# Feature stage of an image tower: the GpSimd half of a subtraction moves to VectorE, and TensorE may run one image ahead

### Which function is being tuned?

```python
IMAGES, TOKENS, DIM, HEADS, BANDS = 16, 512, 192, 12, 6   # of the kernel; a patch is 3 * 192 = 576 numbers

def _L0_tok_ref(xyz, freq_bands, W):          # the part in which the change acts
    b, c, n, d = xyz.shape
    xb = 2.0 * jnp.pi * xyz[..., None] * freq_bands
    feat = jnp.concatenate([jnp.sin(xb), jnp.cos(xb)], axis=-1)
    feat = feat.reshape(b, n, -1)
    return jnp.einsum('bnf,of->bno', feat, W)
...
    h = _L0_tok_ref(x, L0_tok_freq_bands, L0_tok_W)
    h = _layernorm(h + _L0_attn_ref(h, L0_attn_w_qkv, L0_attn_w_proj, L0_attn_b_proj), axis=-1)
    h = _layernorm(h + _L0_ffn_ref(h, L0_ffn_W1, L0_ffn_b1, L0_ffn_W2, L0_ffn_b2, L0_ffn_Wr1, L0_ffn_br1, L0_ffn_Wr2, L0_ffn_br2), axis=-1)
    return h
```

### What does the change do?

GpSimd's loop is removed. VectorE subtracts for both waves in one instruction, and one semaphore for each parity takes the place of two. The float16 tiles are exactly as wide as their band. TensorE's program for an image is a function; images 0 and 1 run without a wait for sums, and each later image waits for the sums of the image two before it, which used the same `acc`. The list `halved` holds all chunks of the band.

```diff
         turns = [work[:, i * WIDE:(i + 1) * WIDE] for i in range(2)]
         absturns = [work[:, (2 + i) * WIDE:(3 + i) * WIDE] for i in range(2)]
         waves = [work[:, (4 + 2 * i) * WIDE:(6 + 2 * i) * WIDE].rearrange("p (t n) -> p t n", t=2) for i in range(2)]
-        feat_h = [sb(f"feat_h{i}", [P, 2, WIDE], F16) for i in range(2)]
-        feat_l = [sb(f"feat_l{i}", [P, 2, WIDE], F16) for i in range(2)]
+        SPLIT = [(FULL + n) * TOKENS for n in range(2)]
+        feat_h = [sb(f"feat_h{i}", [P, 2, SPLIT[i]], F16) for i in range(2)]
+        feat_l = [sb(f"feat_l{i}", [P, 2, SPLIT[i]], F16) for i in range(2)]
         w_hl = sb("w_hl", [P, NCH, 2, DIM], F16)
         wabs = sb("wabs", [P, 1], F32)
         wmax = sb("wmax", [P, 1], F32)
         turns_ready = [sem(f"turns_ready{i}") for i in range(2)]
         waves_ready = [sem(f"waves_ready{i}") for i in range(2)]
         high_ready = [sem(f"high_ready{i}") for i in range(2)]
-        low_sin_ready = [sem(f"low_sin_ready{i}") for i in range(2)]
-        low_cos_ready = [sem(f"low_cos_ready{i}") for i in range(2)]
+        low_ready = [sem(f"low_ready{i}") for i in range(2)]
         feat_used = [sem(f"feat_used{i}") for i in range(2)]
         h_ready, h_out = sem("h_ready"), sem("h_out")
         UNITS = BANDS // 2
         def _(pool):
             pool.wait_ge(maxed, START + 1)
             nc.gpsimd.partition_all_reduce(wmax[:, :], wabs[:, :], P, RMAX).then_inc(w_max_ready, 1)
-            with pool.Fori(0, IMAGES) as i:
-                for b in range(BANDS):
-                    n, hi = b % 2, (FULL + b % 2) * TOKENS
-                    pool.wait_ge(high_ready[n], START + i * UNITS + (b // 2 + 1))
-                    pool.wait_ge(feat_used[n], START + i * UNITS + b // 2)
-                    nc.gpsimd.tensor_tensor(feat_l[n][:, 1, 0:hi], waves[n][:, 1, 0:hi], feat_h[n][:, 1, 0:hi],
-                                            ALU.subtract).then_inc(low_cos_ready[n], 1)
 
         @block.vector
         def _(dve):
                 nc.vector.tensor_scalar(whole[:, 0:hi], turns[n].bitcast(I32)[:, 0:hi], 0x7FFFFFFF, None,
                                         ALU.bitwise_and).then_inc(turns_ready[n], 1)
 
-            def low_sines(i, b):
-
-                n, hi = b % 2, (FULL + b % 2) * TOKENS
+            def lows(i, b):
+
+                n = b % 2
                 dve.wait_ge(high_ready[n], START + i * UNITS + (b // 2 + 1))
                 dve.wait_ge(feat_used[n], START + i * UNITS + b // 2)
-                nc.vector.tensor_tensor(feat_l[n][:, 0, 0:hi], waves[n][:, 0, 0:hi], feat_h[n][:, 0, 0:hi],
-                                        ALU.subtract).then_inc(low_sin_ready[n], 1)
+                nc.vector.tensor_tensor(feat_l[n][:, :, :], waves[n][:, :, 0:SPLIT[n]], feat_h[n][:, :, :],
+                                        ALU.subtract).then_inc(low_ready[n], 1)
 
             def tokens(i, a):
                 dve.wait_ge(feat_used[1], START + (i + 1) * UNITS)
                         angles(i, a, b + 1)
                     elif after:
                         angles(i + 1, 1 - a, 0)
-                    low_sines(i, b)
+                    lows(i, b)
                     if before and b == 1:
                         tokens(i - 1, 1 - a)
 
                 for b in range(BANDS):
                     n, hi = b % 2, (FULL + b % 2) * TOKENS
                     act.wait_ge(turns_ready[n], START + i * UNITS + (b // 2 + 1))
-                    act.wait_ge(low_sin_ready[n], START + i * UNITS + b // 2)
-                    act.wait_ge(low_cos_ready[n], START + i * UNITS + b // 2)
+                    act.wait_ge(low_ready[n], START + i * UNITS + b // 2)
                     nc.scalar.activation(waves[n][:, 0, 0:hi], turns[n][:, 0:hi], ACT.Sin,
                                          scale=TURN).then_inc(waves_ready[n], 1)
                     nc.scalar.activation(waves[n][:, 1, 0:hi], absturns[n][:, 0:hi], ACT.Sin, bias=quarter[:, 0:1],
                                          scale=-TURN).then_inc(waves_ready[n], 1)
                     act.wait_ge(waves_ready[n], START + i * (2 * UNITS) + (2 * (b // 2) + 2))
                     act.wait_ge(feat_used[n], START + i * UNITS + b // 2)
-                    nc.scalar.activation(feat_h[n][:, :, 0:hi], waves[n][:, :, 0:hi], ACT.Copy).then_inc(high_ready[n], 1)
+                    nc.scalar.activation(feat_h[n][:, :, :], waves[n][:, :, 0:SPLIT[n]], ACT.Copy).then_inc(high_ready[n], 1)
 
         @block.tensor
         def _(pe):
             pe.wait_ge(w_ready, START + 1)
-            with pe.Fori(0, IMAGES // 2) as pair:
+
+            def image(i, a):
+                for b in range(BANDS):
+                    n = b % 2
+                    chunks = [(2 * k + t, s, t) for k, (band, s) in enumerate(CHUNKS) if band == b for t in range(2)]
+                    halved = [(k, s, t) for k, s, t in chunks if (s + 1) * TOKENS <= SPLIT[n]]
+                    pe.wait_ge(high_ready[n], START + i * UNITS + (b // 2 + 1))
+                    for k, s, t in halved:
+                        for q in range(TB):
+                            block_of = feat_h[n][:, t, s * TOKENS + q * P:s * TOKENS + (q + 1) * P]
+                            nc.tensor.matmul(acc[a][:, q, 0:2 * DIM], block_of, w_hl[:, k, :, :].rearrange("p a d -> p (a d)"),
+                                             start=(k == 0), stop=False)
+                    pe.wait_ge(low_ready[n], START + i * UNITS + (b // 2 + 1))
+                    for k, s, t in halved:
+                        for q in range(TB):
+                            block_of = feat_l[n][:, t, s * TOKENS + q * P:s * TOKENS + (q + 1) * P]
+                            last = nc.tensor.matmul(acc[a][:, q, 0:DIM], block_of, w_hl[:, k, 0, :],
+                                                    start=False, stop=(b == BANDS - 1 and k == halved[-1][0]))
+                    last.then_inc(feat_used[n], 1)
+
+            image(0, 0)
+            image(1, 1)
+            with pe.Fori(0, IMAGES // 2 - 1) as pair:
                 for a in range(2):
-                    i = pair * 2 + a
-                    pe.wait_ge(h_ready, START + i)
-                    for b in range(BANDS):
-                        n = b % 2
-                        chunks = [(2 * k + t, s, t) for k, (band, s) in enumerate(CHUNKS) if band == b for t in range(2)]
-                        pe.wait_ge(high_ready[n], START + i * UNITS + (b // 2 + 1))
-                        for k, s, t in chunks:
-                            for q in range(TB):
-                                block_of = feat_h[n][:, t, s * TOKENS + q * P:s * TOKENS + (q + 1) * P]
-                                nc.tensor.matmul(acc[a][:, q, 0:2 * DIM], block_of, w_hl[:, k, :, :].rearrange("p a d -> p (a d)"),
-                                                 start=(k == 0), stop=False)
-                        pe.wait_ge(low_sin_ready[n], START + i * UNITS + (b // 2 + 1))
-                        pe.wait_ge(low_cos_ready[n], START + i * UNITS + (b // 2 + 1))
-                        for k, s, t in chunks:
-                            for q in range(TB):
-                                block_of = feat_l[n][:, t, s * TOKENS + q * P:s * TOKENS + (q + 1) * P]
-                                last = nc.tensor.matmul(acc[a][:, q, 0:DIM], block_of, w_hl[:, k, 0, :],
-                                                        start=False, stop=(k == NCH - 1))
-                        last.then_inc(feat_used[n], 1)
+                    pe.wait_ge(h_ready, START + pair * 2 + (a + 1))
+                    image(pair * 2 + (a + 2), a)
     return counters
```

### Where does the old version spend its time?

How to read it: one execution, slowest core, us unless ns; L and a number is a source line. 1 busy time by engine, 2 the same in 40 slices (tenths; PEclk the granted TensorE clock), 3 DMA queues, 4 the chain that set the end, 5 groups by cost and what they waited for, 6 DMA issues and landing times. The chain is left out here.

```text
span 5626.0 us, 198571 instructions
## 1 busy us (share of the span) xinstructions
PE 4651.3 (83%) x84786; PEld 3606.0 (64%) x84787; DVE 4007.4 (71%) x8485; ACT 3109.6 (55%) x4426; POOL 837.1 (15%) x394
## 2 busy tenths in 40 slices
PE   4667766766859999999999999999999469699960
PEld 3445544544428888888888888888888335477740
DVE  8889889886536777777777777777787644355545
ACT  4566666664335666665666666666665323277740
POOL 2444444443000000000000000000000013300027
PEclk9888888888879999999999999999999676699985
DMA  1000000000320000000000000000000222222223
GB/s 57 25 25 13 25 25 13 25 25 17 103 49 14 15 21 15 21 15 15 21 15 21 15 21 15 20 16 15 21 15 9 82 66 76 86 68 69 65 63 109
DMA packets 186921, 198.18 MB, mean 35 GB/s; under 512 B 86848, under 2 KB 167040, under 8 KB 183552
## 3 DMA queue, kind: packets, MB, share of 16 engines
q1 hardware_dynamic: 173824, 160.79, 9.6%
q0 software_dynamic: 12288, 25.18, 1.5%
HBM read 123.00 MB, written 62.91 MB: 33 GB/s over the span
## 5 line engine op out<-in xcount | busy, mean ns | idle before, releaser
L643 PE MATMUL y_ps<-k_sb,x_sb 128*12 128x256 f16 x58368 | 1705.6, 275 | 21.5 <-DVE x_sb L880 13.0
L643 PEld LDWEIGHTS y_ps<-k_sb,x_sb 128*12 128x12 bf16 x58368 | 1433.4, 88 | 209.9 <-issue 38.7
L257 PE MATMUL acc<-w_hl,feat_h 128*128 128x384 f16 x3456 | 642.0, 350 | 424.5 <-DVE h_sb L203 299.3
L762 ACT ACTIVATE y_sb<-y_ps 128x256 f32<-128x256 f32 x912 | 347.6, 381 | 920.9 <-PE y_ps L643 920.9
L257 PEld LDWEIGHTS acc<-w_hl,feat_h 128*128 128x128 f16 x3456 | 356.1, 104 | 685.6 <-issue 370.3
L150 POOL TENSOR_TENSOR feat_l<-work,feat_h 128x2048 f16<-128x2048 f32 x96 | 576.3, 6003 | 778.5 <-ACT feat_h L241 739.8
L771 ACT ACTIVATE k_new<-cos,k_bias 128x512 f32<-128x512 f32 x768 | 520.3, 682 | 166.5 <-PE cos L670 166.4
L653 PEld LDWEIGHTS turned_x<-rows_in,y_sb 128*128 128x128 f32 x3648 | 478.1, 191 | 118.9 <-issue 71.6
L911 DVE CUSTOM_DVE_ANT_0 plan<-plan,u_rows,v_last 128x512 f32<-128x512 f32 x768 | 535.2, 744 | 4.1
L653 PE MATMUL turned_x<-rows_in,y_sb 128*128 128x16 f32 x3648 | 527.0, 258 | 8.6 <-ACT y_sb L762 8.4
L241 ACT ACTIVATE feat_h<-work 128x4096 f16<-128x4096 f32 x96 | 388.2, 4044 | 201.5 <-PE acc L264 199.4
(11 more groups left out here) (253 smaller groups left out, 7286.5 us busy)
## 6 DMA issues: line engine op xcount, KB each, us to landing
xt<-in_x_dram SPq DMA_DIRECT2D x16, 1280.0 KB, 5.8
x_in_sb<-expert_rows SPq DMA_DIRECT2D x39, 384.0 KB, 3.2
expert_results<-y_sb SPq DMA_DIRECT2D x39, 384.0 KB, 2.5
q_left<-q_parts SPq DMA_DIRECT2D x192, 64.0 KB, 2.9
q_right<-q_parts SPq DMA_DIRECT2D x192, 64.0 KB, 2.9
v_parts<-v_sb SPq DMA_DIRECT2D x16, 408.0 KB, 2.4
v_in_sb<-v_parts SPq DMA_DIRECT2D x48, 136.0 KB, 3.3
h_tokens<-h_sb SPq DMA_DIRECT2D x16, 384.0 KB, 2.5
```

Of the source, the lines that this page charges most:

```text
L257: nc.tensor.matmul(acc[a][:, q, 0:2 * DIM], block_of, w_hl[:, k, :, :].rearrange("p a d -> p (a d)"), start=(k == 0), stop=False)
L643: last = nc.tensor.matmul(y[a][32 * c:32 * c + XW, :, :], high[:, j, XW * h:XW * (h + 1)], k_sb[s][:, h, :, at:at + P], start=(h == 0 and ...
```

### How long did it take before?

| what | before |
|---|---|
| median of 3 executions | 5643.05 us |
| the profiled execution's own time | 5627.77 us |
| its span | 5626.0 us |
| busy over the whole span: PE, DVE, ACT, POOL | 4651.3, 4007.4, 3109.6, 837.1 us |
| POOL, L150, whole run | 96 instructions, 576.3 us |
| PE idle ahead of L257, whole run | 424.5 us, 299.3 of it until `h_sb` of L203 |
| first and last `h_sb` (L203) start | 155.7 and 1389.1 us |

### What happened to the run time?

New time over old: 0.9484, so faster.

The kernel takes 5350.41 us after the change (median of 4 executions, 5347.17 to 5362.31), against 5643.73 us before (median of 4, 5639.24 to 5648.45). The ratio is 0.9484, 95% interval 0.9467 to 0.9501, so 293 us are gone. The forecast was 5355 us, within 5325 to 5390.

A forecast was written before the change was run, and what follows sets the result against it. VectorE's program was taken to bound the feature stage, stretched by GpSimd's subtraction and TensorE's wait for the sums. Gains of 259, 20 and some 9 us make 288: 5643 - 288 = 5355 us, range 5325 to 5390.

The forecast's parts named there:

- VectorE's steps return to their undisturbed lengths: Feature stage: without GpSimd subtracting, VectorE's first angle step, 6.48 us in two pieces, would take 1.6; even-band angles 4.9.
- An image takes about 64.7 us, bound by VectorE alone: Feature stage: two bands 20.7 us, an image 62 plus 2 for sums; ScalarE (50.7) and TensorE (57.0 or less) below.
- VectorE's own extra work fills its gap for ScalarE: Ahead of an odd band's remainder, VectorE waited 2.18 us for ScalarE; its own extra 2.1 us would fill that.
- The wait for the sums holds up ScalarE's buffers: At each image's start TensorE stands 19.97 us until the sums are written, holding buffers ScalarE needs; the change removes this.
- The steps of the sum: Feature stage: 14 image steps of 83.2 us gain 18.5 each, 259; the last step, 67 to about 47, gives 20.
- The first image gives some 9 us: Start of the feature stage: the first image was to add some 9 us to the 288 us gain.
- Nothing behind this stage changes: After the feature stage: the later stages keep their time, so the whole 288 us comes off 5643.
- TensorE falls to 1.2 GHz: Feature stage: TensorE, with less rest, gets the lower clock; 110 us per image, kernel near 6070 us; chance of slower 0.03.

### Why was the prediction right?

The main cause of the 293 us is that GpSimd no longer holds VectorE: moving the subtraction gave 147 us by itself, and 256 where TensorE already ran ahead (5606.6 to 5350.4). VectorE and GpSimd take turns in this stage; with GpSimd's subtraction put back beside the changed kernel, on data that nobody else reads, the kernel took 5739.0 us in place of 5350.4, and VectorE's first angle step 10.29 us in place of 1.68. So the cosine's remainder was hardly in parallel: on GpSimd it cost VectorE 8.6 us in two bands, on VectorE it costs 4.8 (4.42 - 2.28 and 5.49 - 2.83). One instruction for both waves in place of two adds a little: from the same lengths 0.14 and 0.17 us a band, an estimated 15 us in all, which no run measured apart.

The two parts of the change depend on each other, as four kernels show (us in all; us per image):

| | TensorE waits for the last sums | TensorE one image ahead |
|---|---|---|
| cosine's remainder on GpSimd | 5641.7; 83.3 | 5606.6; 80.4 |
| cosine's remainder on VectorE | 5495.2; 74.0 | 5350.4; 64.65 |

The move alone gives 147 us, the freer TensorE alone 35; together they give 293 (each pair against its own runs of before). What VectorE does in an image shows why (windows view from the first to the fifteenth sums, divided by 14, in us; the last column is TensorE's granted clock):

| kernel | image | VectorE busy | VectorE idle | clock |
|---|---|---|---|---|
| before | 83.3 | 73.5 | 9.9 | 0.84 |
| subtraction moved alone | 74.0 | 64.1 | 9.8 | 0.87 |
| TensorE ahead alone | 80.4 | 73.4 | 7.0 | 0.88 |
| both | 64.65 | 64.05 | 0.6 | 0.97 |
| both, GpSimd put back | 88.5 | 87.9 | 0.6 | 0.84 |
| both, without the cosine's remainder | 56.65 | 49.65 | 7.0 | 0.98 |

On GpSimd the subtraction cost VectorE 23.8 us of an image (73.5 and 87.9 against 49.65 and 64.05 without it), on VectorE it costs 14.4. So half of the 18.7 us gained per image is busy time, 9.4, and the move alone gives it. The other half, 9.3, is idle time, and neither part removes it alone: with the move alone the wait for the sums keeps it, and with TensorE ahead alone VectorE stands 2.18 us for ScalarE ahead of each of the three odd remainders. Therefore the wait for the sums costs 145 us once the subtraction is moved, and only 35 before.

Point by point:

- *VectorE's steps return to their undisturbed lengths.* Right: 1.28 us for the first step of an even band, 1.68 for an odd one (1.6 was estimated), 4.42 and 5.49 us for the remainders of both waves.
- *An image takes about 64.7 us, bound by VectorE alone.* Right: 64.65 us, with VectorE busy 64.41 of 65. Without the cosine's remainder an image took 56.65 us, so VectorE was the bound, and by 8 us.
- *VectorE's own extra work fills its gap for ScalarE.* Right: its idle time ahead of the remainders fell from 155.7 us (L194) to 9.7 (L187) over the whole run. It took both parts: with the move alone 148.3 us were left, with TensorE ahead alone 112.0.
- *The wait for the sums holds up ScalarE's buffers.* Right: with that wait put back alone, TensorE was idle 18.50 us, ScalarE 14.72 and VectorE 9.9 at an image's start, and the kernel took 5495.2 us.
- *The steps of the sum.* Fourteen images gave 14 x (83.32 - 64.65) = 261 us (259 predicted), the last step 18.6 (20 predicted; 67.0 to 48.4 us).
- *The first image gives some 9 us.* This term was mis-sized, and the prediction gave no working for it: the first sums came 16.9 us earlier (155.7 to 138.8). They come after eight bands, and in three of the four pairs GpSimd had held VectorE, at some 5.9 us each (26.8 us a pair with TensorE ahead alone, 20.9 after). The kernel with TensorE ahead alone had its first sums at 155.9 us, the one with the subtraction moved alone at 138.8.
- *Nothing behind this stage changes.* Within the scatter of the runs. From the last sums to the end of the span the profiled executions took 4236.9 us before and 4268.3 after; the four experiments, whose later stages are the same, took 4249.2 to 4262.9. So the two profiled spans differ by only 265.5 us where the medians differ by 293. The profiled execution of before (5627.8 us) was faster than any of its 11 others. With the medians in place of the profiled times, and the same feature stage, the rest comes to some 4253 us before and 4256 after (an estimate), so that 297 us of the stage leave 293.
- *TensorE falls to 1.2 GHz* was the strongest way to slower. It did not happen: the granted clock of an image rose from 0.85 to 0.97, with TensorE busy 56 of 65 us. Neither part of the change raised it so far alone (0.87 and 0.88 in the table).

The Trainium skill, page "SBUF — State Buffer", section "Who interferes with whom", says that VectorE and GpSimd share one pair of ports as an exclusive lock for a whole instruction, whichever came first, and that an instruction with at most one input in SBUF and outside the two-port modes does not contend. The traces agree: VectorE's first step ended as GpSimd's work ended (10.29 us in place of 1.68), VectorE's remainder that began first kept its 5.49 us, and the steps that read PSUM kept 1.01 and 1.02 us.

The Trainium skill, page "Perfetto Trace Analysis", section "Optimizing Scalar/DVE Operations", warns that moving work between these two engines might not help, as they share a port. Here the way back paid: 5641.7 to 5495.2 us by that move alone.

### What carries over to other kernels?

Where VectorE and GpSimd both work on SBUF as here, add their times as a first estimate instead of taking the larger (28 us of GpSimd's work cost 23.9): work given to GpSimd in such a stage is a gain only as far as VectorE is idle in that time or reads PSUM, and a VectorE instruction that takes several times its usual length beside a GpSimd one shows the hold. Look for the same instruction undisturbed elsewhere in the trace; a program's sum from those lengths forecast this stage within 0.1 us per image. When two losses share an engine's time, try each repair alone before judging it: the second one here was worth 35 us by itself and 145 behind the first.

### What did the runs show of the hardware?

- The hold between VectorE and GpSimd did not meet every instruction; what set the free ones apart is that they read PSUM. With GpSimd busy, VectorE's subtractions and angle steps on SBUF stood until GpSimd was through (1.68 us became 10.29), but the two steps that scale the sums from PSUM took 1.01 and 1.02 us, as ever. That is 2 of the 4 us by which 28 us of extra GpSimd work per image cost only 23.9, and the kernel with TensorE ahead alone took 80.4 us per image where 82 were expected: its sums were hidden beside GpSimd.
- Only a few instructions paid for the hold, and short ones too. With GpSimd's two subtractions back to back (15.29 us, some 5.4 of them behind VectorE's remainder), the two pieces of one angle step took 6.08 and 4.29 us where some 1.28 and 0.48 are usual, one behind each subtraction, and the next step its usual 3.01 us or so. A group's mean hides this: L177 had a mean of 2693 ns over 144 instructions before, and no undisturbed length near it.
- The end of TensorE's long rest did not by itself bring the clock back. With TensorE ahead alone it no longer stood some 20 us at an image's start, but 4.18 us for `feat_h` ahead of one odd band, and then the clock granted was 0.50, the lower of its two levels, from 580.90 to 585.00 us: 40 matmuls took 8.95 us. In the changed kernel it stood 2.04 us at the same place, the clock was 1.00 from 628.60 to 632.00, and they took 6.67.
